# Two dependent chains on VectorE written turn by turn, a residual added in place, a branch flag loaded earlier, and the experts' steps moved behind the selection

### What is the reference?

```python
attn = jnp.einsum('bhnd,bhmd->bhnm', q, k) * SCALE          # 12 heads of 16
kth = jax.lax.top_k(attn, TOPK)[0][..., -1:]                # TOPK = 100
attn = jnp.where(attn >= kth, attn, -jnp.inf)
attn = jax.nn.softmax(attn, axis=-1)
...
gate, up = minimum(gu[..., :I], 7), clip(gu[..., I:], -7, 7)
activated = (up + 1.0) * gate * sigmoid(1.702 * gate)
down = jnp.einsum('bsei,eih->bseh', activated, Wd) + bd     # two experts of eight, weighted
```

### What does the change do?

Five things, all on VectorE, in the slot loop.

1. a_start and a_rank become a_start_and_rank: the instructions of both alternate, and each waits for all marks but the last few. Rank is worked out with fewer steps: a product rank x (rank - 15) is compared with a limit made from the ties, and the number outside is summed in the same instruction. The carriers are gone.
2. residual becomes, in the slot loop, add_to_h: it adds into h itself, takes the statistics from h and writes them straight to mv.
3. The register load of a_full becomes a_load_flag, first in the slot s = 0, ahead of a_keep and a_steps. The branch stays where it was.
4. a_top no longer waits at its end and stands between m0_first and m0_act; a_picked follows it, a_thresholds stands behind m0_act, and m0_weigh, m0_hidden and a_keep come after that.
5. A chain may now be left with marks that nobody has waited for; `settle()` waits for them before the semaphore is cleared.

```diff
+EDGE = (WINDOW / 2) ** 2 - ((WINDOW - 1) / 2) ** 2
...
+    def settle(self):
+
+        if self.k:
+            self.wait()
...
+            def add_to_h(ph, b, acc, ready, value, hs):
+
+                dv.wait_ge(ready, value)
+                hv = h[:, 2 * b:2 * b + 2, :].rearrange("p g c -> p (g c)")
+                dv.tensor_tensor(hv, hv, acc[0:P, 0:2 * C], ALU.add).then_inc(hs, 1)
+                stats.start()
+                dv.wait_ge(hs, b + 1)
+                ge(dv, stat_set[ph], b)
+                for half in (0, 1):
+                    stats.mark(dv.bn_stats(sums[ph - 1][:, half, :], h[:, 2 * b + half, :]))
+                stats.wait()
+                for half in (0, 1):
+                    ins = dv.bn_aggr(mv[ph][:, 2 * b + half, :], sums[ph - 1][:, half, :])
+                ins.then_inc(stat_set[ph], 1)
...
                 ge(dv, step_set, period - 2)
                 carry()
+                top.settle()
                 top.start()
...
+            def a_start_and_rank(u, r):
+
+
+
+                top.settle()
                 top.start()
...
+                if u:
+                    n, ub = u[3:]
+                    way, mx = tiny[:, 0, :], rowmax[:, ub, :]
+                    q = 1 - n_par(u)
+                    first, end = thr[:, q, 0, :], ends[:, q, :, 0, :]
+                    dv.wait_ge(s_set, UH * (n + 1))
+                    top.mark(dv.tensor_reduce(mx, s_sb[:, ub, :, 0:N], AX.X, ALU.max))
+                if r:
+                    nr = r[3]
+                    m = n_par(r)
+                    places, limit, outside = tiny[:, 1, :], tiny[:, 2, 0:1], tiny[:, 2, 1:2]
+                    dv.wait_ge(signs_set[3], nr + 1)
+                    top.mark(dv.tensor_scalar(tied, mk[:, m, :, :].rearrange("p t n -> p (t n)"), 0.0, None,
+                                              ALU.is_equal, ALU.add, accum_out=ties[:]))
+                    top.mark(dv.tensor_scalar(rank[:, m, :], signs[:, 3, :], 0.5, TOPK - 1.0 - N / 2,
+                                              ALU.mult, ALU.add))
+                if u:
+                    top.mark(dv.memset(end[:, Y_LO, :], FAR))
+                    top.mark(dv.memset(end[:, Y_HI, :], -FAR))
+                    top.wait(but=4 if r else 2)
+                    top.mark(dv.scalar_tensor_tensor(way, s_sb[:, ub, :, N], -1.0 / N, mx, ALU.mult, ALU.add))
+                if r:
+                    top.wait(but=3 if u else 0)
+                    top.mark(dv.scalar_tensor_tensor(places, rank[:, m, :], WINDOW - 1.0, rank[:, m, :],
+                                                     ALU.subtract, ALU.mult))
+                    top.mark(dv.tensor_scalar(limit, ties[:], -SHIFT, EDGE, ALU.mult, ALU.add))
+                if u:
+                    top.wait(but=2 if r else 0)
+                    top.mark(dv.scalar_tensor_tensor(first, way, GUESS - 1.0, mx, ALU.mult, ALU.add))
+                    top.mark(dv.tensor_scalar(nmx[:, ub, :], mx, -scale, None, ALU.mult))
+                if r:
+                    top.wait(but=2 if u else 0)
+                    top.mark(dv.tensor_scalar(spots[:], places, limit, None, ALU.is_ge, ALU.add, accum_out=outside))
+                if u:
+                    top.wait(but=2 if r else 1)
+                    top.mark(dv.scalar_tensor_tensor(end[:, T_LO, :], way, -FAR * SLOPE, first, ALU.mult, ALU.add))
+                if r:
+                    top.wait(but=1 if u else 0)
+                    ge(dv, bad_ps, nr)
+                    dv.scalar_tensor_tensor(bad[:], outside, FULL, ties[:],
+                                            ALU.mult, ALU.add).then_inc(bad_set, 1)
+                if u:
+                    top.wait()
+                    dv.scalar_tensor_tensor(end[:, T_HI, :], way, FAR * SLOPE, first,
+                                            ALU.mult, ALU.add).then_inc(start_set, 1)
...
+            def a_load_flag(u):
+
+                dv.wait_ge(bad_read, u[3] + 1)
+                dv.reg_load(flag, badi[0:1, 0:1])
+
             def a_full(u):
...
-                dv.wait_ge(bad_read, n + 1)
-                carry()
-                dv.reg_load(flag, badi[0:1, 0:1])
                 with dv.If_ne(flag, 0):
...
                     top.mark(dv.max(m16[:, t, 8:16], work[:, t, :]))
+
+            def a_picked(u, s):
+
                 top.wait()
-                if s % 2:
-                    two = slice(2 * s - 2, 2 * s + 2)
-                    top.link(dv.tensor_tensor(picked, hot[:, two, :], m16, ALU.mult))
-                    top.link(dv.tensor_reduce(kth[:, two], picked, AX.X, ALU.add))
+                top.mark(dv.tensor_tensor(picked, hot[:, 2 * s - 2:2 * s + 2, :], m16, ALU.mult))
+
+            def a_thresholds(u, s):
+
+                top.wait()
+                top.mark(dv.tensor_reduce(kth[:, 2 * s - 2:2 * s + 2], picked, AX.X, ALU.add))
...
                 if s == 0:
+                    if old:
+                        a_load_flag(old)
                     if last:
                         a_keep(last, 3)
...
                 if new:
                     m0_first(*new)
+                if old:
+                    a_top(old, s)
+                    if s % 2:
+                        a_picked(old, s)
                 if was:
                     m0_act(*was)
+                if old and s % 2:
+                    a_thresholds(old, s)
                 if new:
                     m0_weigh(*new)
                 if was:
                     m0_hidden(*was)
-                if old:
-                    a_top(old, s)
-                    if s % 2:
-                        a_keep(old, s - 1)
-                if s == 1 and unit(i, g, p, 1):
-                    a_start(unit(i, g, p, 1))
-                if s == 1 and unit(i, g, p, 4):
-                    a_rank(unit(i, g, p, 4))
+                if old and s % 2:
+                    a_keep(old, s - 1)
+                if s == 1:
+                    a_start_and_rank(unit(i, g, p, 1), unit(i, g, p, 4))
```

More of the change, by code:

```diff
@@ L215, in build @@
         st6 = sb("st6", [P, 2, 6])
+        sums = [sb(f"sums{i}", [P, 2, 6]) for i in range(2)]
         mvb = sb("mvb", [P, 2, 2])
@@ L252, in build @@
         bad = own([P, 1], late)
+        spots = sb("spots", [P, UT])
         junk = own([P, UT * N // 2], late).bitcast(mybir.dt.bfloat16).rearrange("p (t n) -> p t n", t=UT)
@@ L1166, in _ @@
             scale = float(DH) ** -0.5
-            def a_start(u):
-                n, ub = u[3:]
-                dv.wait_ge(s_set, UH * (n + 1))
-                carry()
[L1173 to L1188, removed]
             def a_steps(b, g, p):
@@ L1231, in a_steps @@
                 dv.tensor_tensor(flat(thr[:, q, 1:4, :]), t, width, ALU.add).then_inc(step_set, 1)
[L1233 to L1242, removed]
-                top.start()
[L1245 to L1253, removed]
-                top.link(dv.scalar_tensor_tensor(tiny[:, 2, 1:2], ties[:], SHIFT, tiny[:, 2, 0:1],
-                                                 ALU.mult, ALU.add))
-                top.link(dv.tensor_scalar(tiny[:, 2, 2:3], tiny[:, 2, 1:2],
-                                          (WINDOW / 2) ** 2, FULL, ALU.is_ge, ALU.mult))
-                dv.scalar_tensor_tensor(bad[:], ties[:], 0.5, tiny[:, 2, 2:3],
-                                        ALU.is_ge, ALU.add).then_inc(bad_set, 1)
@@ L1471, in _ @@
                 if b is not None:
-                    residual(2, b, bank[6], down_ps[0], 12 * b + 12, h_set["B"])
+                    add_to_h(2, b, bank[6], down_ps[0], 12 * b + 12, h_set["B"])
                 b = at_slot(T, LG_AT + 1)
@@ L1497, in _ @@
                 if g == 0 and s == 2 and has(i - 3):
-                    residual(1, i - 3, bank[0], proj_ps[0], i - 2, h_set["A"])
+                    add_to_h(1, i - 3, bank[0], proj_ps[0], i - 2, h_set["A"])
                 b = at_slot(T, X_AT - 1)
```

1 line of the change is left out of this document (added).

### Where does the old version spend its time?

How to read it: one execution, slowest core, us unless ns; L and a number is a source line. 1 busy time by engine, 2 the same in 40 slices (tenths; PEclk the granted TensorE clock), 3 DMA queues, 4 the chain that set the end, 5 groups by cost and what they waited for, 6 DMA issues and landing times.

```text
span 2821.8 us, 39986 instructions
## 1 busy us (share of the span) xinstructions
PE 2506.4 (89%) x11650; PEld 2110.6 (75%) x11650; DVE 1948.4 (69%) x6490; ACT 1531.7 (54%) x4856; POOL 72.5 (3%) x45
## 2 busy tenths in 40 slices
PE   7778799898898898988888877899999899999999
PEld 3456677677776777777777767778887799999998
DVE  3278899999999999999999999864444232222222
ACT  1498887777777777777776774211111222222222
POOL 0000000000000000000000000000000110011110
PEclk9755567867778778778768777899999899999999
DMA  3000000000000000000000010130000000000000
GB/s 118 0 1 1 1 19 16 12 19 16 12 20 16 12 19 16 12 19 16 12 19 16 12 19 17 27 107 1 0 0 0 1 7 6 6 3 6 6 6 9
DMA packets 35000, 44.10 MB, mean 16 GB/s; under 512 B 6054, under 2 KB 33676, under 8 KB 34060
## 3 DMA queue, kind: packets, MB, share of 16 engines
q1 hardware_dynamic: 32208, 38.57, 5.4%
q10 hardware_dynamic: 2592, 3.33, 0.4%
HBM read 38.43 MB, written 3.20 MB: 15 GB/s over the span
## 4 chain that ended last, share of the span: by engine, by line
PE 41%; DVE 41%; issue 9%; ACT 6%; POOL 1%; DVEq 1%; DMA 0%; SPq 0%; ACTq 0%; POOLq 0%
PE bank L457 18%; PE bank L706 7%; DVE late L1327 4%; DVE late L1324 4%; DVE late L1344 3%; ACT late L919 3%; DVE late L1330 3%; DVE late L1245 3%; DVE late L1174 3%; DVE late L1320 3%; PE bank L536 2%; DVE extra L1455 2%; DVE extra L1446 2%; PE bank L767 2%; PE bank L571 2%
## 5 line engine op out<-in xcount | busy, mean ns | idle before, releaser
L919 ACT ACTIVATE late<-arena,late 125x250 bf16<-125x250 f32 x1152 | 561.3, 492 | 0.0
L1517 DVE TENSOR_TENSOR pair<-pair,arena 128x500 f32<-128x500 f32 x192 | 139.3, 726 | 443.1 <-PE bank L706 349.3
L571 PEld LDWEIGHTS bank<-vaug,late 125*125 125x125 f32 x1536 | 252.5, 240 | 167.1 <-ACT late L929 113.0
L457 PE MATMUL bank<-xT,late 128*128 128x250 f32 x1536 | 360.9, 378 | 0.0
L571 PE MATMUL bank<-vaug,late 125*125 125x17 f32 x1536 | 240.8, 293 | 120.8 <-ACT late L929 78.6
L536 PE MATMUL bank<-late 16*125 16x251 f32 x768 | 303.0, 530 | 21.3 <-ACT arena L896 20.4
L1033 ACT ACTIVATE pair<-bank 128x500 f32<-128x500 f32 x192 | 112.7, 587 | 382.5 <-PE bank L457 382.3
L457 PEld LDWEIGHTS bank<-xT,late 128*128 128x128 f32 x1536 | 287.0, 192 | 26.3
L706 PE MATMUL bank<-late,pair 128*125 128x192 f32 x1536 | 280.5, 326 | 0.0
L457 PE MATMUL bank<-extra,w_b_g 128*128 128x250 f32 x768 | 276.1, 495 | 0.8
L706 PEld LDWEIGHTS bank<-late,pair 128*125 128x125 f32 x1536 | 258.3, 187 | 9.5 <-DVE pair L1517 0.4
(11 more groups left out here) (178 smaller groups left out, 3954.4 us busy)
## 6 DMA issues: line engine op xcount, KB each, us to landing
late<-comb_rows SPq DMA_DIRECT2D x128, 125.0 KB, 3.0
late<-comb_rows SPq DMA_DIRECT2D x128, 62.5 KB, 2.6
late<-in_d SPq DMA_DIRECT2D x1, 3072.0 KB, 9.9
out_h<-extra ACTq DMA_DIRECT2D x16, 187.5 KB
late<-in_d SPq DMA_DIRECT2D x1, 2304.0 KB, 14.9
arena<-in_frames SPq DMA_DIRECT2D x1, 1562.5 KB
w_b_g<-in_b_g SPq DMA_DIRECT2D x1, 1536.0 KB
w_b_u<-in_b_u SPq DMA_DIRECT2D x1, 1536.0 KB
```

What stands on the lines that cost most here:

```text
L457: ins = pe.matmul(dst, lhs(t), rhs(t), start=t == 0, stop=t == 1)
L571: ins = pe.matmul(bank[4][0:P, at:at + VW], pT[:, s % 2, kh, half * P:half * P + P], vaug[:, p, kh, UH * g + s, :], start=kh == 0, stop=kh ...
L919: ins = sc.activation(mk[:, n_par(u), t, :] if k == 3 else junk[:, t, :], s_sb[:, ub, t, 0:N], ACT.Sign, bias=thr[:, (n_par(u) + k + 1) % ...
L1517: dv.tensor_tensor(hid[:, s % 2, :, :], gl[:, s % 2, :, :], c, ALU.mult).then_inc(hid_set[1], 1)
```

### What were the times without the change?

| | us |
|---|---|
| median of three executions (2815.48 to 2827.93) | 2818.47 |
| the profiled execution | 2823.92 |
| its span, first to last instruction | 2821.8 |
| VectorE busy in the span | 1948.4 (69%) |
| TensorE busy | 2506.4 (89%) |
| ScalarE busy | 1531.7 (54%) |
| mean granted clock of TensorE | 0.825 |

### What was expected?

VectorE, busy 94 to 95% of periods where both blocks run, was taken to bound the slot loop. 62 + 27 + 5 + 13 + 1 - 5 = 103 us off 2818.5 gave 2715, range 2697 to 2760.

### Did it help?

The edit saved 4.3% of the run time.

| | before | changed |
|---|---|---|
| median, us | 2823.2 (four executions) | 2700.9 (four executions, 2700.5 to 2704.1) |
| ratio to before | | 0.957, 95% interval 0.954 to 0.960 |
| profiled span, us | 2821.8 | 2702.2 |
| VectorE busy, us | 1948.4 | 1862.4 |
| TensorE's granted clock over the span | 0.825 | 0.851 |

The median of before moved from 2818.5 to 2823.2 with one more execution; the two profiled spans differ by 119.6 us, and I use those where I say where the time went.

The account below looks back on a forecast made before the run.

Parts of the forecast that it names:

- A turn is worth about 0.12 us: VectorE's short operations: a turn taken by another chain saves about 0.12 us, from starts 0.08 apart independent, 0.21 dependent.
- the second rival: Turns are worth nothing and only the number of operations counts: 35 us saved, 2783; chance 0.05.
- Start and rank: Joint block of start and rank: 6.82 us becomes 5.41, saving 1.4 a period, 62 us in 44 periods.
- Selection: End of selection, with experts' operations covering waits: 0.66 us saved a period, 27 us in 41 periods.
- The waits at L1455 and L1446: VectorE's waits for TensorE's L634 and for the tanh, 6.9 us: both come later, 5 us counted as gained.
- The residual: Residual in place without the copies, 28 times in the loop: 0.48 us saved each, 13 us.
- The flag: Flag's load moved from the branch to behind its cast: 1 us gained, bounds 16 gained and 5 lost.
- Given back: 5 us lost again: ScalarE sets the pace in seven attention-only periods, and TensorE at low clock is late here and there.
- Rival 1: TensorE takes over as the bound, giving back only part of its waits: 61 us saved, 2757; chance 0.14.
- Rival 3: Slower than before: m0_hidden behind the selection makes TensorE's m0_down late; at 0.9 a slot, 2860; chance 0.05.
- Rival 4: Waits' own sequencer cost fills the turns: start and rank at 0.15 a place, not 0.09; 2741; chance 0.08.

Follow-up runs that it names:

- the experts-first run: Changed kernel with the experts' three later steps ahead of the selection again, and product, sum and keep one behind the other: 2730.0 us against 2700.9.
- the one with all four undone: Changed kernel with load at the branch, experts' steps ahead of selection, start and rank one behind the other, residual by copies: 2776.1 us against 2700.9.
- the kernel with the two operations ahead of the branch: Kernel with the flag's load behind the keep, plus the experts' first two operations ahead of the branch in slots s = 0: 2694.6 us.

### Why was the prediction right, and where it was off?

The forecast was 103 us (2715), the spans say 119.6 and the medians 122 (2700.9, inside 2697 to 2760). The bound was read rightly, and of the mechanism what counted most: VectorE's share of the periods rose to 96 to 98%, and the undone parts add up. That the total came so near is in part luck: half of the largest term had another reason, and what was given back and what came unforeseen behind the loop partly cancel.

- **A turn is worth about 0.12 us.** Right: 0.07 to 0.08 apart with turns, 0.20 without. This is also the answer to the second rival: with as many instructions but no turns the kernel is 32 us slower. The rule of the Trainium skill in "VectorE: DVE Perf Modes", section "The DRAIN you can't avoid", that a semaphore between two operations costs nothing, does not hold for the operations of 125x8 and 125x24 here. Nor is the cost one of short operations alone: of the kernel before, L1176 below reads what the reduction L1174 (1015.69, 2.23 long) writes and starts 2.26 behind it, while L1253 of the changed kernel, which doesn't read it, starts 2.15 behind the same reduction (962.05, 964.20).

```profile
1017.95 0.17 DVE L1176 TENSOR_SCALAR late<-late 125x8 f32<-125x8 f32 x1
```

- **Start and rank, 1.4 us a period, 62 in all.** It was 1.59, 57.2 in 36 periods, some 70 in all. The prediction allowed 1.10 for the ten places, the memsets, the read and the end, and they measure 0.95; and it laid nearly all of the gain to turns. Half of it, 0.82 us, is work and waits that the new form does without. Its end came out right, its reason by half.
- **Selection, 0.66 a period, 27 in all.** 0.77 (27.7 in 36 periods). The odd slots save 0.25 and not 0.22, and at two waits, not three: nothing stands between the last MAX8 and the product, which starts 0.77 behind the pair as before. The prediction also gave the even slot's stall to the move; the experts-first run shows that dropping the wait at the end of a_top covers it without the move.
- **The waits at L1455 and L1446, 5 us.** Both lines are gone, all 6.9 us of them. But 5.5 us of waits for the up-projection and the router's product came in the same periods, so that little was won on balance; that the table's rest is 5.2 us confirms nothing. With the experts ahead again the one for TensorE is back, 4.5 us in 6 times.
- **The residual, 0.48 us, 13 in all.** 0.50; undone, 17 us.
- **The flag, 1 us.** 12.1 gained at the branch and 12.0 lost behind the cast in 36 periods; undone, 3 us within scatter. The 0.79 from which the term was taken is one of two kinds of gap, as the last section tells; the saving at the branch was 0.34 all the same. What the prediction had no row for, that nothing follows the cast in one period of three and what follows in the others covers only a part, held: the keep starts 0.63, 1.35 and 0.83 us behind the cast where it had started 0.07, 0.97 and 0.83 behind it.
- **Given back, 5 us.** Here a term failed, in both directions. Ahead of the experts' first slot ScalarE holds the pace: 2.3 us won in the whole of it, where 7 x 1.4 less 5 had been left, so of some 11 us that the block was shorter there, about 9 were given back. And behind the last attention unit, where the prediction saw nothing that matters, 7.1 us were won, 6.3 of them up to the last down-projection, in a stretch in which TensorE is busy for nine tenths. From the end of the last hot step it took 106.5 us at a granted clock of 0.91 before and 100.2 at 0.97 after (0.91 is the clock of 1774 to 1881 us in before's table of stretches). It is not one of the four parts that does it: from the last hot step to the end the changed kernel takes 1040.6 us, the one with all four undone 1041.4, the one before 1047.7. TensorE spent more of the stretch at 2.4 GHz. In the traces of the other kernels of this document that compute the whole, the same stretch takes 99.7 to 103.1 us at 0.93 to 0.98, so some of the 6.3 us may be scatter between executions; the cause of the rest stays open, with one trace of before.
- **Rival 1, TensorE takes over.** Not yet, but it is near. It still waits for the keep, 37.5 us over 570 to 1430 us of the changed kernel against 40.4 over 600 to 1500 before. The colder clock that this rival feared did not come: over the 36 periods the granted clock was 0.80 instead of 0.76, and TensorE was busy 1067.6 us instead of 1133.9 with the same work. With the four parts undone it is 0.76 again. TensorE's waits of the changed kernel:

```profile
PE bank L565 <- DVE late L1378: 37.5, 19, 3.7
PE bank L579 <- ACT late L937: 34.9, 28, 2.8
```

  When VectorE was relieved of 82 us more, 59 came through; of 11.9 us saved behind the cast, 7.4.
- **Rival 3, the late hidden step.** The distance that decides shrank as forecast. The tightest pairs of the 36 periods are now 1.87 us apart (end of L1489 at 1071.14, L642 at 1073.01), where I had left 2.6, and TensorE wasn't held there. The 6.0 us that I started from were not the tightest pair of before: that is 5.16 (end of L1455 at 1599.60), and less 3.4 it leaves 1.8, close to the 1.87 measured. In the last four periods the pairs come closer, and once, at 1653.76, TensorE waits 0.73 us for L1489.

```profile
1070.73 0.41 DVE L1489 SCALAR_TENSOR_TENSOR extra<-late,extra 128x250 f32<-128x250 f32 x1
...
1073.01 0.89 PE L642 MATMUL bank<-w_b_d,extra 128*125 128x192 f32 x4
```

- **Rival 4, places of 0.15 us.** Excluded: ten places with all that stands between them take 0.95 us.

### What carries over to other kernels?

Where an engine in order is the bound and its short operations form chains, write independent chains turn by turn, and put a long operation of other work where a chain must wait; count first how many of the steps and waits could simply go, which here was worth as much. A register load was free here right behind a long operation, and cost its time and that of the wait for its source where the engine's queue was empty. And after each gain look whose wait comes next: behind 120 us of VectorE's time, TensorE already took a third of the next gains.

### What did the hardware show that I had not expected?

The skipped branch costs two different amounts. From the end of the last step to the hot step, the gap that the trace calls idle is 0.17 in some periods of the changed kernel and 0.47 in others; in the sequencer's records the time from the branch to its next instruction is 0.14 to 0.17 or 0.44 to 0.53 us. Of the 44 skipped branches 22 are of the long kind in the changed kernel and 27 in the one before, whose gaps ahead of the hot step fall into two kinds likewise, near 0.5 and near 0.8 with the load in them. It goes with the place in the program and not with the time: the changed kernel, the one with the load at the branch, the one with the experts first and the one with the load behind the keep have the same instructions in another order, and in all four the same 22 branches are long; the ones with no turns and with the residual by copies have more instructions, and in them 24 and 25 branches are long, in part others. In the kernel with the two operations ahead of the branch the long ones are still there, and hidden, since VectorE works on L1462 meanwhile. What it depends on was not tried.

```profile
984.53 0.29 DVE L1336 TENSOR_TENSOR hot<-w_iota,late 125x128 f32<-125x128 f32 x1 [0.17 <-DVE late L1232]
...
1017.16 0.29 DVE L1336 TENSOR_TENSOR hot<-w_iota,late 125x128 f32<-125x128 f32 x1 [0.47 <-DVE late L1232]
```
